# Spreading the rows of B and C over 128 partitions: DMA and TensorE broadcasts replaced by staged rows and GpSimd partition broadcasts

## Chip, cores and metric

One Trainium2 chip, all 8 cores, each with its own share of the work and no traffic between cores. The metric is the device time of the slowest core in microseconds (us). All arrays are float32.

## What is computed

Cut to what matters here: a sequence of 640 tokens per batch entry (128 from a state-space layer, 512 of text) goes through a Mamba mixer and a routed low-rank feed-forward layer.

```python
h = concat([s4d_kernel(...), txt], axis=1)
# mixer, on layernorm(h): D = 2048 channels, N = 16 states, R = 64
u, gate = split(x @ W_in.T)
u = silu(conv4(u) + conv_b)
dt, Bm, Cm = split(u @ Wx.T, [R, R + N])           # 64 + 16 + 16 columns
dt, Bm, Cm = rmsnorm(dt), rmsnorm(Bm), rmsnorm(Cm)
delta = softplus(dt @ Wdt.T + dt_bias)
state = exp(delta_t * A) * state + (delta_t * u_t) * B_t       # [channel, state n]
y_t = sum_n state[:, n] * C_t[n]
h = h + ((y + u * D_param) * silu(gate)) @ W_out.T
h = h + routed_ffn(layernorm(h))                   # 64 experts, top 16
```

## The kernel before, in words

Two cores share a batch entry. Each holds 640 token slots (TOK) in two halves of 320: the "warm" half, of which the scan needs only the end state, and the "full" half, whose outputs the core writes. The program is three blocks with a barrier of all engines between them: `front_part` (the S4 kernel, layer norm, the projection to u, convolution, SiLU, the product with W_x, the three RMS norms), `scan_part` and `output_part`.

**Slots.** In each half the first 131 slots (LATE_SLOTS) depend on the S4 rows and are worked out late; the rest, "early", is ready sooner. `ssmT` holds the 96 rows dt, B and C by token. Its early slots are written when `rms(EARLY)` has run (semaphore `ssm_ok` 1), its late slots by `rms(LATE)` at the very end of the front block (L556). The spreading splits each half at slot 134 (BC_LATE): 186 early slots and 134 late ones.

**What is spread.** In the scan each of the 16 chunks of 128 channels runs 16 states, 256 steps in all. Step k = 16c + n needs row n of B and of C on all 128 partitions: `b_bc` (640 slots of each row, in the tensor raw_bc) and `c_bc` (the 320 full slots). They are spread once and used by all chunks.

- Early slots: SP stores them to a DRAM scratch `bc_scr` (L252), waits for the landing and reads them back with DMAs whose source is repeated for all 128 partitions (`load_bc`, L117 and L118): seven groups of states (BC_FROM), three DMAs each, five groups at the end of the front block and two at the start of the scan block.
- Late slots: in the scan block TensorE multiplies `ssmT` by a one-row selector (`spread_bc`, L1046 for B, L1047 for C), and the result is copied from PSUM: states 0 to 11 by VectorE (`copy_bc`, L967) ahead of the first step, states 12 to 15 by ScalarE (L841) during steps 1 to 7.

**The steps.** GpSimd makes `drive` = du x b_bc[n] (L910), one state at a time for k = 0 and 1, then two at a time into a ring of six; `du` of the next chunk is its L892. ScalarE makes two exponentials (L834, L836). VectorE runs `warm` (L936, a multiply with a sum), `scan` (L943) and `product` (L949, state x c_bc), and once a chunk `spans` (L922, L927; in chunk 0 also du, L926). TensorE adds the products into `y_ps` (L1074) and does the gate projection (L1008), the step projection (L1001) and the output units. At the start of the scan block the order of VectorE is: 10 states copied, `spans(0)`, two states copied, `warm(0)`. GpSimd waits before each drive for du, for the DMA group of that state and for its late copies. SP issues `load_bc` of the last two groups, then the gate weights `w_g`.

**End of the front block.** TensorE computes WARM_PRODUCTS products (L662) whose results nobody reads, from the write of x_ok on. The weight chunks `w_u` (512 KB) come through a ring of three; SP's order is load of chunk 27, store of the early rows, loads of chunks 28 to 31, and `load_bc`. GpSimd has nothing to do in the front block after its S4 work (L400).

## Time and profile before

| what | value |
|---|---|
| time, median of 3 runs | 743.05 us (738.75 to 765.32) |
| the profiled execution | 739.01 us |
| its span, core 5, the slowest | 737.2 us (cores 729.8 to 737.2) |
| time outside the span | 739.01 - 737.2 = 1.8 us |
| busy: VectorE, TensorE, GpSimd, ScalarE | 87%, 86%, 54%, 56% |
| front block / scan block / output block start | 0 / 203.6 us / about 664 us |

The trace is of core 5, in us from its first instruction. A busy share is a mean over the whole span; what a part of the start of the scan is worth is read from the instructions around it.

### The profile page before, as it was taken

What the parts mean: (1) busy time and instruction counts of PE and PEld (TensorE: products, weight loads), DVE (VectorE), ACT (ScalarE), POOL (GpSimd) and SP (SyncE); (2) the same over time, 40 slices, a digit from 0 to 9 for tenths busy, and PEclk for the clock granted to TensorE, in tenths of its full rate; (3) what the DMA queues carried; (4) which work ended last, traced back from release to release, by engine and by line L of the source; (5) the groups of instructions that cost most, each with busy time, mean ns of one, the idle gap of its engine ahead of it and who ended that gap; (6) DMA issues with size and microseconds to landing.
All of it is one profiled execution on the core that took longest, in us unless ns stands there. A gap on an engine that the chain in (4) does not pass through costs nothing. (4 is left out here: it accounts for less than half of the span.)

```text
span 737.2 us, 8940 instructions; the slowest of 8 cores (729.8 to 737.2 us)
## 1 busy us (share of the span) xinstructions
PE 632.1 (86%) x2278; PEld 334.0 (45%) x2278; DVE 643.4 (87%) x1463; ACT 410.1 (56%) x882; POOL 395.8 (54%) x168
## 2 busy tenths in 40 slices
PE   2999989999878768879779889898889789997897
PEld 2734444479554334334334344354344345453543
DVE  5999998359579999999999999999999999996732
ACT  2740113224337777777678678678678668761210
POOL 0180000000038987977988888878878878861100
PEclk9999999999898898688899999899999789999999
DMA  8222322158780024000000020200002200005301
GB/s 247 78 78 79 94 58 85 58 145 232 141 186 8 31 86 146 31 32 0 31 31 1 31 79 11 87 32 1 30 18 85 101 1 29 1 1 176 128 29 43
DMA packets 24740, 50.87 MB, mean 69 GB/s; under 512 B 5104, under 2 KB 12720, under 8 KB 24304
## 3 DMA queue, kind: packets, MB, share of 16 engines
q1 hardware_dynamic: 23968, 47.72, 21.7%
q10 hardware_dynamic: 720, 2.58, 1.2%
q8 instruction: 18, 0.29, 0.2%
q14 instruction: 34, 0.28, 0.1%
HBM read 48.40 MB, written 1.88 MB: 68 GB/s over the span
## 5 line engine op out<-in xcount | busy, mean ns | idle before, releaser
L910 POOL TENSOR_TENSOR drive<-du,raw_bc 128x1280 f32<-128x1280 f32 (+1 forms) x129 | 340.9, 2660 | 197.6 <-DVE du L926 162.1
L943 DVE TENSOR_TENSOR_SCAN state<-full_decay,s,drive 128x320 f32<-128x320 f32 x256 | 226.3, 884 | 0.1
L834 ACT ACTIVATE warm_decay<-span,a_par 128x320 f32<-128x320 f32 x256 | 135.6, 530 | 109.4 <-DVE s4T L936 97.3
L1074 PE MATMUL y_ps<-prod,ident 128*128 128x320 f32 x256 | 107.6, 510 | 38.9 <-DVE prod L949 38.8
L836 ACT ACTIVATE full_decay<-span,a_par 128x320 f32<-128x320 f32 x256 | 131.3, 513 | 0.0
L936 DVE SCALAR_TENSOR_TENSOR s4T<-warm_decay,drive 128x320 f32<-128x320 f32 x256 | 122.0, 476 | 5.5 <-ACT warm_decay L834 4.2
L594 PE MATMUL u_ps<-xnT,w_place 128*128 128x512 f32 (+1 forms) x304 | 114.5, 537 | 1.3 <-ACT raw_bc L277 1.2
L1074 PEld LDWEIGHTS y_ps<-prod,ident 128*128 128x128 f32 x256 | 44.3, 203 | 104.9 <-DVE prod L949 88.9
L1008 PE MATMUL dt_ps<-xnT,w_g_sb 128*128 128x320 f32 x256 | 91.5, 439 | 0.0
L594 PEld LDWEIGHTS u_ps<-xnT,w_place 128*128 128x128 f32 x304 | 54.5, 199 | 57.9 <-issue 54.2
L1032 PE MATMUL unit_ps<-w_place,u_all 128*128 128x512 f32 (+1 forms) x168 | 72.9, 604 | 0.0
L1074 PE MATMUL y_ps<-w_place,ident 128*128 128x320 f32 x128 | 53.7, 504 | 11.5 <-DVE w_place L949 11.5
L949 DVE TENSOR_TENSOR prod<-state,c_bc 128x320 f32<-128x320 f32 x128 | 62.5, 488 | 0.0
L1074 PE MATMUL y_ps<-s4T,ident 128*128 128x320 f32 x128 | 53.7, 505 | 10.2 <-DVE s4T L949 10.2
L1008 PEld LDWEIGHTS dt_ps<-xnT,w_g_sb 128*128 128x128 f32 x256 | 49.4, 194 | 20.8 <-issue 1.4
L892 POOL TENSOR_TENSOR du<-span,u_all 128x640 f32<-128x640 f32 x15 | 31.7, 2110 | 37.6 <-DVE span L922 37.6
L277 ACT COPY raw_bc<-u_ps 128x512 f32<-128x512 f32 x16 | 9.3, 586 | 72.4 <-PE u_ps L594 72.4
L548 DVE SCALAR_TENSOR_TENSOR u_all<-raw_bc,conv_w,u_all 128x378 f32<-128x378 f32 (+1 forms) x96 | 46.2, 547 | 0.2
L1074 PEld LDWEIGHTS y_ps<-w_place,ident 128*128 128x128 f32 x128 | 24.1, 211 | 42.3 <-DVE w_place L949 32.2
L1074 PEld LDWEIGHTS y_ps<-s4T,ident 128*128 128x128 f32 x128 | 24.6, 213 | 39.4 <-DVE s4T L949 28.9
L949 DVE TENSOR_TENSOR w_place<-state,c_bc 128x320 f32<-128x320 f32 x64 | 31.3, 489 | 0.0
L949 DVE TENSOR_TENSOR s4T<-state,c_bc 128x320 f32<-128x320 f32 x64 | 31.3, 488 | 0.0
(240 smaller groups left out, 759.0 us busy)
## 6 DMA issues: line engine op xcount, KB each, us to landing
w_place<-in_w_u SPq DMA_DIRECT2D x32, 512.0 KB, 3.8
w_g_sb<-in_w_g SPq DMA_DIRECT2D x16, 512.0 KB, 3.6
w_place<-in_w_out SPq DMA_DIRECT2D x4, 1280.0 KB, 9.2
w_place<-in_w_out SPq DMA_DIRECT2D x3, 1024.0 KB, 6.0
w_place<-in_rows ACTq DMA_DIRECT2D x4, 512.0 KB, 9.1
w_a_sb<-in_w_a SPq DMA_DIRECT2D x1, 2048.0 KB, 12.2
w_b_sb<-in_w_b SPq DMA_DIRECT2D x1, 2048.0 KB, 18.4
raw_bc<-bc_scr SPq DMA_DIRECT2D x4, 372.0 KB, 9.2
```

The costliest lines, as they stand in the source:

```text
L548: dve.scalar_tensor_tensor(out=u, in0=r, scalar=tap, in1=u, op0=ALU.mult, op1=ALU.add).then_inc(counter, 1)
L594: last = pe.matmul(out, w_u[:, j % RING_W, m, :], columns[:, m, :], start=(m == 0), stop=(m == KC - 1))
L834: act.activation(warm_decay, span[:, c % 2, rest], ACT.Exp, scale=a_par[:, k:k + 1]).then_inc(wexp_ok, 1)
L836: act.activation(full_decay[k % 2], span[:, c % 2, step], ACT.Exp, scale=a_par[:, k:k + 1]).then_inc(fexp_ok, 1)
L892: pool.tensor_tensor(du[:, c % 2], span[:, c % 2, both_steps], u_all[:, c], ALU.mult).then_inc(du_ok, 1)
L910: pool.tensor_tensor(drive[:, k % RING_U:k % RING_U + many], du[:, c % 2].unsqueeze(1).broadcast_to([P, many, TOK]), b_bc[:, n:n + many], ...
L936: dve.scalar_tensor_tensor(out=junk, in0=warm_decay, scalar=1.0, in1=drive[:, k % RING_U, 0:WARM], op0=ALU.mult, op1=ALU.mult, accum_out=s ...
L943: dve.tensor_tensor_scan(state[k % 2], full_decay[k % 2], drive[:, k % RING_U, WARM:], s0[:, k % N:k % N + 1], ALU.mult, ALU.add).then_inc ...
L949: dve.tensor_tensor(prod[k % RING_C], state[k % 2], c_bc[:, k % N], ALU.mult).then_inc(prod_ok, 1)
L1008: mm = pe.matmul(g_ps, w_g[:, c % 2, m, :], xnT[:, m, WARM - HS:WARM - HS + FULL], start=(m == 0), stop=(m == KC - 1))
L1032: mm = pe.matmul(unit_ps[to], u_all[:, c, WARM + P * i:WARM + P * i + n], w_out[half][:, c - GROUPS[g][0], :], start=(g == 0 and c == GROU ...
L1074: pe.matmul(y_ps, ident[:], prod[k % RING_C], start=False, stop=(n == N - 1)).then_inc(sum_ok, 1)
```

## The change

The DRAM scratch, its broadcast DMAs and twelve of the sixteen TensorE spreads go. Rows are staged instead on partitions 0, 32, 64 and 96 (row 4g + q on partition 32q) by `stage_bc`, two small DMAs for four states, straight from `ssmT`. GpSimd's `partition_broadcast` then copies one staged row to all 128 partitions: for each state one for B and one for C.

- Early slots: eight staging DMAs by SP between the weight chunks 27 and 28; in the front block GpSimd waits for all eight and issues 32 broadcasts (372 elements for B, 186 for C).
- Late slots: states 0 to 3 as before by TensorE and VectorE, with no copies after `spans(0)`; states 4 to 15 from six staging DMAs at the head of SP's scan block. GpSimd spreads states 4 to 9 (12 broadcasts, 268 and 134 elements) ahead of the first drive, and states 10 and 11, 12 and 13, 14 and 15 behind the drives of steps 2-3, 4-5 and 6-7, after a wait for that drive.
- ScalarE copies nothing. WARM_PRODUCTS goes from 4 to 2. `ssm`, `ssm_t`, `ssm_r` move within their room to make place for the staged rows.

```diff
@@ -67,8 +67,8 @@
 SILU_TEXT = {11: (0, 1, 2), 12: (3, 4), 13: (5,), 14: (6,)}
 S4_ROOT_AFTER, S4_TRANSPOSE_AFTER, S4_COPY_AFTER = 10, 12, 13
 MS_EARLY_AT, SQUARES_EARLY_AT, ROOTS_EARLY_AT, RMS_EARLY_BEFORE, BC_EARLY_AFTER = 4, 2, 4, 6, 11
-WARM_PRODUCTS = 4
-BC_FRONT, BC_ACT = 5, 12
+WARM_PRODUCTS = 2
+BC_COPIED, BC_FIRST, STAGED = 4, 10, 4
 CST_S4 = 6
 LATE_SLOTS = HS + PAD
 BC_LATE = LATE_SLOTS + PAD
@@ -78,7 +78,6 @@
 GROUPS = (range(0, 5), range(5, 9), range(9, 14), range(14, DC))
 SPACING, COPY_AFTER = (2, 2, 1), (2, 2, 1)
 O_UNITS = ((0, 0), (0, 1), (None, 2), (1, 0), (1, 1))
-BC_FROM = (0, 1, 2, 4, 6, 8, 12)
...
 RING_W = 3
@@ -108,14 +107,12 @@
     return t.rearrange("p (x t) -> p x t", x=2)
 
 
-def load_bc(eng, a, keep, first, last):
-
-    rows, slots = halves_of(a["bc_scr"]), slice(BC_LATE, WARM)
-    for g in range(first, last):
-        lo, hi = BC_FROM[g], (*BC_FROM[1:], N)[g]
-        for x in range(2):
-            eng.dma_start(keep["b_bc"][:, lo:hi, WARM * x + BC_LATE:WARM * x + WARM], rows[lo:hi, x, slots].partition_broadcast(P)).then_inc(keep["bc_ld"][g], DMA)
-        eng.dma_start(keep["c_bc"][:, lo:hi, slots], rows[N + lo:N + hi, 1, slots].partition_broadcast(P)).then_inc(keep["bc_ld"][g], DMA)
+def stage_bc(eng, b_rows, c_rows, stage, g, done):
+
+
+    n = slice(STAGED * g, STAGED * g + STAGED)
+    for rows, to in ((b_rows, stage[0]), (c_rows, stage[1])):
+        eng.dma_start(to[0:P:P // STAGED, g], rows[n]).then_inc(done, DMA)
 
 
 def front_part(nc, a, sem, keep):
...
-        ssm, ssm_t, ssm_r = (room_r[0:RBC, 2 * TOK + TOK * x:2 * TOK + TOK * (x + 1)] for x in range(3))
+        ssm, ssm_t, ssm_r = (room_r[0:RBC, TOK * x:TOK * (x + 1)] for x in range(3))
...
+        EARLY_ROW = WARM - BC_LATE
+        stage = (room_r[:, 3 * TOK:3 * TOK + STAGED * 2 * EARLY_ROW].rearrange("p (g x t) -> p g x t", g=N // STAGED, x=2),
+                 swp0[:].rearrange("p h v -> p (h v)")[:, 0:STAGED * EARLY_ROW].rearrange("p (g t) -> p g t", g=N // STAGED))
...
+        st_ld = sem("st_ld")
...
@@ -249,14 +252,13 @@
                 load_wu(j)
                 if j == DC + BC_EARLY_AFTER:
                     sp.wait_ge(ssm_ok, 1)
-                    sp.dma_start(halves_of(a["bc_scr"])[:, :, BC_LATE:], halves_of(ssmT[R:RBC, :])[:, :, BC_LATE:]).then_inc(keep["bc_st"], DMA)
+                    for g in range(N // STAGED):
+                        stage_bc(sp, halves_of(ssmT[R:R + N])[:, :, BC_LATE:], ssmT[R + N:RBC, WARM + BC_LATE:], stage, g, st_ld)
 
                 for x in range(2):
                     if j == S4_AFTER[x] + RING_W:
                         store_s4(x)
                         load_s4(x)
-            sp.wait_ge(keep["bc_st"], DMA)
-            load_bc(sp, a, keep, 0, BC_FRONT)
 
...
@@ -399,6 +401,12 @@
             link(pool.tensor_scalar(s["q2r"], s["mr"], -2.0, 1.0, ALU.mult, ALU.mult))
             link(pool.tensor_scalar(s["q2i"], s["mi"], -2.0, 1.0, ALU.mult, ALU.mult))
             pool.sem_inc(q_ok, 1)
+
+            pool.wait_ge(st_ld, DMA * 2 * N // STAGED)
+            for n in range(N):
+                g, q = divmod(n, STAGED)
+                pool.partition_broadcast(halves_of(keep["b_bc"][:, n])[:, :, BC_LATE:], stage[0][32 * q:32 * q + 1, g])
+                pool.partition_broadcast(keep["c_bc"][:, n, BC_LATE:], stage[1][32 * q:32 * q + 1, g])
 
...
@@ -721,17 +729,16 @@
         STEPS = DC * N
 
 
-        bc_mm, bc_cp, bc_cp_act = sem("bc_mm"), sem("bc_cp"), sem("bc_cp_act")
-        BC_RING = 4
-        bc_ps = lambda n: (y_bank, *state_bank, unit_ps)[n % BC_RING if n < BC_ACT else BC_RING - 1]
+        bc_mm, bc_cp, bc_pl, st_ld = sem("bc_mm"), sem("bc_cp"), sem("bc_pl"), [sem(f"st_late{g}") for g in range(N // STAGED)]
+        bc_ps = lambda n: (y_bank, *state_bank, unit_ps)[n]
         late = slice(0, BC_LATE)
...
-        b_part = lambda n: (halves_of(b_bc[:, n])[:, :, late], halves_of(bc_ps(n)[:, 0:2 * BC_LATE]))
-        c_part = lambda n: (c_bc[:, n, late], bc_ps(n)[:, 2 * BC_LATE:3 * BC_LATE])
-        BC_COPY = {2 * x + 1: n for x, n in enumerate(range(BC_ACT, N))}
-        BC_SPREAD = {2 * x: n for x, n in enumerate(range(BC_ACT, N)) if x}
-
+        b_part = lambda n: halves_of(b_bc[:, n])[:, :, late]
+        c_part = lambda n: c_bc[:, n, late]
+        stage = (keep["w_place"][:, 0:STAGED * 2 * BC_LATE].rearrange("p (g x t) -> p g x t", g=N // STAGED, x=2),
+                 keep["w_place"][:, STAGED * 2 * BC_LATE:STAGED * 3 * BC_LATE].rearrange("p (g t) -> p g t", g=N // STAGED))
...
+        BC_AFTER = {n: range(BC_FIRST + n - 2, BC_FIRST + n) for n in range(2, N - BC_FIRST + 2, 2)}
 
...
@@ -764,7 +771,8 @@
                              ).then_inc(wo_ld[x], DMA)
 
 
-            load_bc(sp, a, keep, BC_FRONT, len(BC_FROM))
+            for g in range(BC_COPIED // STAGED, N // STAGED):
+                stage_bc(sp, halves_of(ssmT[R:R + N])[:, :, late], ssmT[R + N:RBC, WARM:WARM + BC_LATE], stage, g, st_ld[g])
             sp.dma_start(w_g[:, 0], a["w_g"][0]).then_inc(wg_ld[0], DMA)
...
@@ -835,11 +843,6 @@
-            def copy_bc(n):
-                act.wait_ge(bc_mm, n + 1)
-                for to, values in (b_part(n), c_part(n)):
-                    act.copy(to, values).then_inc(bc_cp_act, 1)
-
...
                 at, (g, x, i) = j % len(O_UNITS), units[j]
@@ -865,8 +868,6 @@
                     k = N * c + n
                     if k + 1 < STEPS:
                         factors(k + 1)
-                    if k in BC_COPY:
-                        copy_bc(BC_COPY[k])
...
+            def spread_bc(n):
+                g, q = divmod(n, STAGED)
+                pool.wait_ge(st_ld[g], 2 * DMA)
+                pool.partition_broadcast(b_part(n), stage[0][32 * q:32 * q + 1, g]).then_inc(bc_pl, 1)
+                pool.partition_broadcast(c_part(n), stage[1][32 * q:32 * q + 1, g]).then_inc(bc_pl, 1)
+
+            for n in range(BC_COPIED, BC_FIRST):
+                spread_bc(n)
             for c in range(DC):
                 for n in range(N):
                     k = N * c + n
                     if n == 0:
                         pool.wait_ge(du_ok, c + 1)
-                    if c == 0 and n in BC_FROM:
-                        pool.wait_ge(keep["bc_ld"][BC_FROM.index(n)], 3 * DMA)
 
                     many = 1 if k < 2 else 2
                     if many == 2 and n % 2:
                         continue
-                    if c == 0 and n < BC_ACT:
+                    if c == 0 and n < BC_COPIED:
                         pool.wait_ge(bc_cp, 2 * (n + many))
-                    elif c == 0:
-                        pool.wait_ge(bc_cp_act, 2 * (n + many - BC_ACT))
+                    if c == 0:
+                        done = BC_AFTER[n - 2][-1] + 1 if n - 2 in BC_AFTER else BC_FIRST if n <= 2 else N
+                        pool.wait_ge(bc_pl, 2 * (done - BC_COPIED))
                     need(pool, scan_ok, k + many - RING_U)
                     pool.tensor_tensor(drive[:, k % RING_U:k % RING_U + many], du[:, c % 2].unsqueeze(1).broadcast_to([P, many, TOK]),
                                        b_bc[:, n:n + many], ALU.mult).then_inc(drive_ok, many)
+                    if c == 0:
+                        for other in BC_AFTER.get(n, ()):
+                            pool.wait_ge(drive_ok, n + many)
+                            spread_bc(other)
                     if n == SPANS_AT + 2 and c + 1 < DC:
                         steps_times_u(c + 1)
...
@@ -963,17 +975,15 @@
             dve.memset(span[:, 1, WARM - 1:WARM], 0.0).then_inc(sc_set, 1)
             def copy_bc(n):
                 dve.wait_ge(bc_mm, n + 1)
-                for to, values in (b_part(n), c_part(n)):
-                    dve.tensor_copy(to, values).then_inc(bc_cp, 1)
+                dve.tensor_copy(b_part(n), halves_of(bc_ps(n)[:, 0:2 * BC_LATE])).then_inc(bc_cp, 1)
+                dve.tensor_copy(c_part(n), bc_ps(n)[:, 2 * BC_LATE:3 * BC_LATE]).then_inc(bc_cp, 1)
 
...
-            for n in range(BC_ACT - 2):
+            for n in range(BC_COPIED):
                 copy_bc(n)
             spans(0)
-            for n in range(BC_ACT - 2, BC_ACT):
-                copy_bc(n)
+            dve.wait_ge(bc_cp, 2 * BC_COPIED)
             warm(0)
-            dve.wait_ge(bc_cp, 2 * BC_ACT)
             for c in range(DC):
                 for n in range(N):
                     k = N * c + n
...
-                        pe.wait_ge(bc_cp_act, 2 * (N - BC_ACT))
+                        pe.wait_ge(bc_cp, 2 * BC_COPIED)
...
@@ -1036,11 +1046,7 @@
 
             def spread_bc(n):
 
-                if BC_RING <= n <= BC_ACT:
-                    pe.wait_ge(bc_cp, 2 * (n - (BC_RING if n < BC_ACT else 1) + 1))
-                elif n > BC_ACT:
-                    pe.wait_ge(bc_cp_act, 2 * (n - BC_ACT))
-                elif n == BC_RING - 1:
+                if n == BC_COPIED - 1:
                     pe.wait_ge(dl_cp, 2)
...
                 pe.matmul(halves_of(bc_ps(n)[:, 0:2 * BC_LATE]), row(n), halves_of(ssmT[:])[:, :, late], start=True, stop=True)
...
-            for n in range(BC_RING - 1):
+            for n in range(BC_COPIED):
                 spread_bc(n)
             step_product(FULL_SLOTS, 1)
-            for n in range(BC_RING - 1, BC_ACT + 1):
-                spread_bc(n)
-            pe.wait_ge(bc_cp, 2 * BC_ACT)
+            pe.wait_ge(bc_cp, 2 * BC_COPIED)
             for c in range(DC):
                 for n in range(N):
                     k = N * c + n
-                    if k in BC_SPREAD:
-                        spread_bc(BC_SPREAD[k])
...
@@ -1382,8 +1384,6 @@
                 keep[name] = sbm(name, shape)
             keep["one"] = keep["ones"][:, 0:1]
             keep["b_bc"] = keep["raw_bc"][:].rearrange("p (n t) -> p n t", n=N)[:, :, 0:TOK]
-            keep["bc_st"] = sem("bc_st")
-            keep["bc_ld"] = [sem(f"bc_ld{g}") for g in range(len(BC_FROM))]
             front_part(nc, a, sem, keep)
```

## Rows read from the trace of the kernel before

**Rows 1.** The page: the span.
```profile
span 737.2 us, 8940 instructions; the slowest of 8 cores (729.8 to 737.2 us)
```

**Rows 2.** Groups by line, VectorE, 262 to 640 us; columns as in the page.
```profile
L943 DVE TENSOR_TENSOR_SCAN state<-full_decay,s,drive 128x320 f32<-128x320 f32 x215 | 190.1, 884 | 0.0
L936 DVE SCALAR_TENSOR_TENSOR s4T<-warm_decay,drive 128x320 f32<-128x320 f32 x216 | 102.9, 476 | 3.0 <-ACT warm_decay L834 3.0
```

**Rows 3.** Timeline, end of the front block: start us, us, engine, line; idle and releaser.
```profile
197.19 6.14 PE L662 MATMUL u_ps<-xnT,w_place 128*128 128x512 f32 x8
...
200.12 0.49 DVE L556 SCALAR_TENSOR_TENSOR ssmT<-w_place,rms_w 96x262 f32<-96x262 f32 x1
...
203.66 0.06 DVE L962 MEMSET span<- 128x1 f32 x1 [3.05 <-PEq L126]
```

**Rows 4.** Timeline of core 3, the same place.
```profile
202.73 0.06 DVE L962 MEMSET span<- 128x1 f32 x1 [0.56 <-PEq L126]
```

**Rows 5.** Timeline, DMA issues of SP in the front block.
```profile
173.57 0.66 SPq L252 DMA_DIRECT2D bc_scr<-ssmT  x1
...
175.49 7.59 SPq L228 DMA_DIRECT2D w_place<-in_w_u  x4
```

**Rows 6.** DMA issues by line: count, KB each, median us to landing.
```profile
s_scr<-c_bc SPq DMA_DIRECT2D x8, 64.0 KB, 2.7
...
bc_scr<-ssmT SPq DMA_DIRECT2D x1, 46.5 KB, 4.6
```

**Rows 7.** Timeline, start of the scan block.
```profile
205.92 0.44 DVE L967 COPY raw_bc<-y_ps 128x268 f32<-128x268 f32 x1 [2.17 <-PE y_ps L1047]
...
206.84 1.00 ACT L812 ACTIVATE sp_tmp<-sp_tmp,ones 128x320 f32<-128x320 f32 x2
...
213.46 0.82 DVE L922 SCALAR_TENSOR_TENSOR span<-span,sp_tmp 128x640 f32<-128x640 f32 x1
...
214.31 0.82 DVE L926 TENSOR_TENSOR du<-span,u_all 128x640 f32<-128x640 f32 x1
```

**Rows 8.** Line 967: durations ns min/median/max.
```profile
L967 DVE COPY raw_bc<-state x6: 412/438/440, 206.5 to 215.8; 128x268 f32<-128x268 f32 x6
L967 DVE COPY c_bc<-state x6: 286/288/291, 206.9 to 216.1; 128x134 f32<-128x134 f32 x6
```

**Rows 9.** Timeline, VectorE: the first steps, warm(0), (2), (5) and (10).
```profile
217.31 0.49 DVE L936 SCALAR_TENSOR_TENSOR s4T<-warm_decay,drive 128x320 f32<-128x320 f32 x1 [0.36 <-POOL drive L910]
...
221.20 0.49 DVE L936 SCALAR_TENSOR_TENSOR s4T<-warm_decay,drive 128x320 f32<-128x320 f32 x1 [0.71 <-issue]
...
227.31 0.49 DVE L936 SCALAR_TENSOR_TENSOR s4T<-warm_decay,drive 128x320 f32<-128x320 f32 x1 [1.23 <-ACT warm_decay L834]
...
235.29 0.47 DVE L936 SCALAR_TENSOR_TENSOR s4T<-warm_decay,drive 128x320 f32<-128x320 f32 x1
```

**Rows 10.** Groups by line and shape, GpSimd: busy us, mean ns.
```profile
L910 POOL TENSOR_TENSOR drive<-du,raw_bc 128x1280 f32<-128x1280 f32 x127 | 337.5, 2674 | 35.5 <-DVE state L943 35.5
...
L910 POOL TENSOR_TENSOR drive<-du,raw_bc 128x640 f32<-128x640 f32 x2 | 3.5, 1758 | 162.1 <-DVE du L926 162.1
...
L383 POOL TENSOR_TENSOR t_s_p<-s_in 128x128 f32<-128x128 f32 x4 | 1.8, 455 | 17.2 <-DMA s_in<-in_s_in 17.0
...
L399 POOL TENSOR_SCALAR t_s_q2r<-t_s_mr 128x128 f32<-128x128 f32 x1 | 0.3, 343 | 0.1
```

**Rows 11.** Timeline, GpSimd and VectorE at the same time.
```profile
44.11 2.43 DVE L471 SCALAR_TENSOR_TENSOR w_place<-u_all 128x2048 f32<-128x2048 f32 x1
...
44.47 2.39 POOL L383 TENSOR_TENSOR t_s_p<-t_s_gi,t_s_inr 128x128 f32<-128x128 f32 x1
```

**Rows 12.** Line 383: durations ns, first and last start; what it waited for.
```profile
L383 POOLq MODIFY_POOL_CONFIG  x2: 11/11/11, 0.7 to 0.8; - x2
...
  DMA s_in<-in_s_in: 17.0, 1
```

**Rows 13.** Line 369: ScalarE's table load.
```profile
L369 ACT ACT_TABLE_LOAD  x1: 1283/1283/1283, 194.5 to 194.5; - x1
```

## The prediction

> **What bounds the kernel now.** I read the page first, then the groups by line, then the chain that ended last, and last the timeline around the two places that the change touches. The span is 737.2 us [rows 1] and the profiled execution took 739.01, so 1.8 us lie outside it and stay. In the steady scan VectorE is the limit: its scan and warm instructions follow one another with almost no idle time in 378 us (0.0 us ahead of 215 scans, 3.0 us ahead of 216 warms) [rows 2], and a step takes (235.29 - 227.31) / 5 = 1.60 us [rows 9]. Nothing of the change reaches chunks 1 to 15, so only three stretches can move: the end of the front block, the way from the scan block's start to warm(0), and steps 0 to 10.
>
> At the end of the front block the last useful instruction is VectorE's L556, which ends at 200.12 + 0.49 = 200.61 [rows 3]. The scan block begins at 203.66, after 3.05 us of idle time put down to TensorE's sequencer: the four unread products began at 197.19 and took 6.14 us, to 203.33 [rows 3]. On core 3 the same gap is 0.56 us [rows 4]; that is what the barrier costs when the products are not late.
>
> From 203.66 to warm(0) at 217.31 [rows 9] are 13.65 us. VectorE copies ten states (first copy at 205.92) and only then starts spans(0) at 213.46, though ScalarE's last input for it was there at 207.84 [rows 7]. du is ready at 214.31 + 0.82 = 215.13 [rows 7], GpSimd makes drive(0), and warm(0) starts 2.2 us after du. From warm(0) to warm(10) are 17.98 us [rows 9], against 16.0 for ten steps of 1.60: 0.71 us are idle ahead of warm(2), where GpSimd has only just made drives 2 and 3, and 1.23 ahead of warm(5), where ScalarE was late [rows 9].
>
> **The change part by part.**
>
> *Two unread products fewer.* 6.14 / 4 = 1.54 us each [rows 3], so they end at 197.19 + 3.1 = 200.3, before VectorE's 200.61. The next block then starts 0.56 us after VectorE, as on core 3 [rows 4], at 201.2: -2.5 us. This needs GpSimd to have finished too, which had nothing to do here before.
>
> *The broadcasts, one price.* No row shows one. Two-input operations of GpSimd give 455 ns for 128 elements and 2674 ns for 1280 [rows 10], so 1.93 ns an element over a fixed 0.21 us. The one-input operation took 343 ns for 128 [rows 10], (343 - 210) / 128 = 1.0 ns an element over the same fixed part. A broadcast reads one row and writes one stream, so I take the one-input price: B and C of a state cost 0.58 + 0.40 = 0.98 us early (372 and 186 elements) and 0.48 + 0.34 = 0.82 late (268 and 134). From above I take the two-input price, 1.50 and 1.20; from below nothing, as if all were hidden.
>
> *Early slots.* SP issues eight small DMAs where one stood. The one took 0.66 us of SP at 173.57, and the next weight load waited until 175.49 [rows 5]; at 0.5 us each SP is free at about 177.6, so one weight chunk leaves 2 us later. It has a ring of three ahead of it, so I count nothing; uncovered it would cost up to 2 us. Small transfers of this kernel landed in 2.7 to 4.6 us [rows 6], so the last is there at about 181.5. Then 16 x 0.98 = 15.7 us of GpSimd, to 197.2, ahead of 200.6 by 3.4 us: hidden. At 1.50 they end at 206.2 (landing at 182.2), and the block ends at 206.8 instead of 203.66: +3.1.
>
> *Start of the scan block*, counted from its barrier. SP's six DMAs (0.55 us each) land about 3 us after issue, so states 4 to 7 are there at 4.1 and 8 and 9 at 5.2. GpSimd: 4 x 0.82 = 3.3, to 7.4; two more, to 9.0. VectorE: the first copy comes 205.92 - 203.66 = 2.26 after the barrier as now, four states of 0.438 + 0.288 = 0.73 us [rows 8] end at 5.2, spans and du take 215.13 - 213.46 = 1.67, so du is ready at 6.9. GpSimd is later, and the drive leaves at 9.0 + 0.1; with the 2.1 us from du to warm(0), warm(0) is at 11.1 against 13.65: -2.5. From below du alone decides: 6.9 + 2.1 = 9.0, -4.6. From above (landing at 5.7, then 6 x 1.20) it is 15.0: +1.4. What is late next is no longer VectorE's copying but GpSimd's queue: the twelve broadcasts stand ahead of drive(0) in it, and VectorE waits for that drive.
>
> *Steps 0 to 10.* Three times, two states' broadcasts (4 instructions, 1.64 us) stand between two drives of 2.67 us [rows 10]; queued behind them are the drives of the steps that VectorE wants next. A pair costs GpSimd 4.3 us, VectorE only 3.2. From warm(0): warm(2) at 3.9 as now, warm(4) at 8.2, warm(6) at 12.5, warm(8) at 16.8, and warm(10) 3.2 later at 20.0, against 17.98: +2.0. From below, with the broadcasts free and the ScalarE wait gone with its copies: 3.9 + 12.8 = 16.7, -1.3. From above (2.4 us a pair): +4.4. After step 8 GpSimd runs ahead again.
>
> *ScalarE's eight copies* and TensorE's spreads in steps 2 to 6 go; both lay beside VectorE but for the 1.23 us ahead of warm(5), which lies inside the new waits for drives, so nothing more is counted. The broadcast DMAs go from queues nobody waits for at that place. The moved rooms of ssm, ssm_t and ssm_r cost nothing.
>
> **Sum.** -2.5 - 2.5 + 2.0 = -3.0 us: 739.0 becomes 736.0 for the profiled execution. The median shown is 743.05, 4.0 above it, so I forecast 740.0. The bounds: -2.5 - 4.6 - 1.3 = -8.4 (734.6) and +3.1 + 1.4 + 4.4 = +8.9 (752). A measurement of this kernel can tell about 2%, 14.9 us, from no change.
>
> **Rivals.**
>
> *GpSimd must change its code between broadcasts and TENSOR_TENSOR* (ends slower). Its sequencer ran two MODIFY_POOL_CONFIG at 0.7 us, ahead of its first TENSOR_TENSOR, and the engine then sat 17.0 us to the landing of its input [rows 12]. So some code is set up for these operations; whether the broadcast's code is resident beside it no row shows. If it is not, one change hides in the idle time of the front block, but the scan block has seven on its path: ahead of drive(0), and there and back around each of the three groups between drives. Price of one: at least the 11 ns recorded, at most the 16.6 us in which it was hidden [rows 12]; ScalarE's load of a function table, the nearest thing with a duration, takes 1.28 us [rows 13]. At 1.28 the seven cost 9 us, 749. At 4.6, the geometric middle of 1.28 and 16.6, they cost 32 us: 772. From (14.9 + 3.0) / 7 = 2.6 us each the kernel is slower by over 2%. For it: the two instructions, and that each change would lie where GpSimd has no lead. Against: the records of 11 ns, and that the row shows only one pair for all of GpSimd's work.
>
> The Trainium skill (GPSIMD Engine Reference, Instruction dispatch) says that the first call after new code is put in pays about 6 us with no instruction shown for it. The trace cannot contradict that, as the only such place lies under the 17.0 us wait [rows 12]; by that figure, an estimate, seven changes cost 42 us and the time would be 782.
>
> *Broadcasts and VectorE block each other, or broadcasts cost as much as two-input operations* (still within 2%). A GpSimd operation of 128 elements took 2.39 us beside VectorE's two-input L471 of 2.43 [rows 11], where it takes 0.455 alone [rows 10]. If the broadcasts of the front block wait like that for each convolution instruction, they run at half pace until 194 and end near 203, and the 2.5 us of the first part are lost; with the dear price everywhere it is the upper bound, 752.
>
> The Trainium skill (SBUF — State Buffer, Who interferes with whom) holds that VectorE with two SBUF inputs and a GpSimd read exclude each other for a whole instruction, so VectorE would be held up as much; the rows agree for GpSimd's side. By it the convolutions would lose about as many instructions of 0.5 us as lie beside them, some 5 us: 745.
>
> *A gain of over 2%* needs 14.9 us, more than the 8.4 that the bound from below gives; it would need a further wait of the start to fall that I do not see.
>
> **Chances.** The forecast 0.43; blocking or dear broadcasts 0.11; code changes 0.42, of which 0.01 at a price under 2.6 us; a large gain 0.04. So faster 0.04, within 2% 0.55, slower 0.41. The likeliest case alone reaches from 734.6 to 752. For eight in ten the range takes in the code changes up to about 6.6 us each (740 + 46 = 786): 733 to 786.
>
> **What would show it.** Right: the scan block starts 0.6 us after L556; du is ready about 7 us after it, warm(0) at about 11; warm(2), (4), (6), (8) lie 4.3 us apart and wait for GpSimd; broadcasts of about 0.4 to 0.6 us. Wrong: MODIFY_POOL_CONFIG between drives with GpSimd idle for microseconds behind them and VectorE waiting for a drive (the code changes); a scan block that starts late with GpSimd as the last engine (dear broadcasts); convolutions longer than 0.42 us (blocking). Chunks 1 to 15 should be as before.

## The result, and the profile after

The changed kernel takes 788.67 us (median of 4 runs, 787.08 to 792.17) against 743.2 to 743.5 for the kernel before in its larger samples; the ratio is 1.0651, 95% interval 1.0566 to 1.0736. Ratios are taken over executions in which neither half of the chip ran at a lower clock, and this one had only two such of the kernel before, 738.75 and 743.05 us; against 743.2 it would be 1.061. It is slower by some 45 us, where 740.0 was forecast and 786 was the upper end of the range. The profiled execution took 792.17 us; it is told of core 1, the slowest. Views below are of the slowest core of their execution unless another is named.

```profile
span 790.4 us, 8879 instructions; the slowest of 8 cores (780.2 to 790.4 us)
```

First the place where nothing should have moved: VectorE's groups by line between 330 and 700 us, which answer to [rows 2].

```profile
L955 DVE TENSOR_TENSOR_SCAN state<-full_decay,s,drive 128x320 f32<-128x320 f32 x211 | 186.3, 883 | 0.0
L948 DVE SCALAR_TENSOR_TENSOR s4T<-warm_decay,drive 128x320 f32<-128x320 f32 x211 | 100.2, 475 | 3.0 <-ACT warm_decay L842 3.0
```

883 and 475 ns with 0.0 and 3.0 us idle, as before. The steady scan is untouched, so the loss lies ahead of it. The next view is GpSimd's timeline over the start of the scan block (start us, us, engine, line, operation; in brackets the idle time ahead and what ended it).

```profile
211.69 0.45 POOL L899 PARTITION_BROADCAST c_bc<-w_place  x1
219.14 5.43 POOL L918 TENSOR_TENSOR drive<-du,raw_bc 128x640 f32<-128x640 f32 x3 [7.00 <-issue]
230.34 0.60 POOL L898 PARTITION_BROADCAST raw_bc<-w_place  x1 [5.77 <-issue]
...
239.48 2.87 POOL L918 TENSOR_TENSOR drive<-du,raw_bc 128x1280 f32<-128x1280 f32 x1 [7.47 <-issue]
248.07 0.60 POOL L898 PARTITION_BROADCAST raw_bc<-w_place  x1 [5.72 <-issue]
...
256.47 2.44 POOL L918 TENSOR_TENSOR drive<-du,raw_bc 128x1280 f32<-128x1280 f32 x1 [6.75 <-issue]
264.70 0.60 POOL L898 PARTITION_BROADCAST raw_bc<-w_place  x1 [5.80 <-issue]
...
273.82 2.87 POOL L918 TENSOR_TENSOR drive<-du,raw_bc 128x1280 f32<-128x1280 f32 x1 [7.46 <-issue]
```

Seven holes, one at each place where the operation changes from broadcast to TENSOR_TENSOR or back: 7.00, 5.77, 7.47, 5.72, 6.75, 5.80 and 7.46, together 46.0 us, none put down to another engine. "issue" is the word for a time in which the engine waited for nothing that the profile shows. The source views of lines 918 and 898 show what stands there on GpSimd's sequencer (durations ns min/median/max, first and last start).

```profile
L918 POOLq MODIFY_POOL_CONFIG  x8: 129/129/129, 212.0 to 266.3; - x8
```
```profile
L898 POOLq MODIFY_POOL_CONFIG  x6: 1/1/1, 224.8 to 259.1; - x6
```

Fourteen records, a pair to a hole, of 129 and 1 ns: the records mark the code changes and do not hold their price. A further pair stands at 51.5 us, ahead of the early broadcasts of L408, where GpSimd then waits 127.0 us for its input. VectorE has no lead to live on. Its timeline (du, the first warm, and the warms behind the first two groups), then the view of waits between 200 and 290 us (engine and line, waited for: us, times, longest):

```profile
214.82 0.82 DVE L938 TENSOR_TENSOR du<-span,u_all 128x640 f32<-128x640 f32 x1
...
220.80 0.49 DVE L948 SCALAR_TENSOR_TENSOR s4T<-warm_decay,drive 128x320 f32<-128x320 f32 x1 [4.43 <-POOL drive L918]
...
242.44 0.49 DVE L948 SCALAR_TENSOR_TENSOR s4T<-warm_decay,drive 128x320 f32<-128x320 f32 x1 [14.48 <-issue]
...
259.00 0.49 DVE L948 SCALAR_TENSOR_TENSOR s4T<-warm_decay,drive 128x320 f32<-128x320 f32 x1 [13.27 <-issue]
```
```profile
DVE s4T L948 <- issue: 42.6, 4, 14.5
...
POOL drive L918 <- issue: 28.7, 4, 7.5
...
POOL raw_bc L898 <- issue: 17.3, 3, 5.8
```

VectorE runs the two steps for which a pair of drives exists and then sits 13 to 14.5 us until the next pair: two code changes less the work that it still had. Its 42.6 us over four waits (the first of them 0.36) and the 4.43 ahead of warm(0) are 47.0 us, about the time lost. The two places at the front are smaller. VectorE's timeline at the end of the front block on core 1, which answers to [rows 3], and on core 3, to [rows 4]; then the granted clock of the same stretches on both (window, length, busy us of PE, PEld, DVE, ACT, POOL with their instructions, PEclk, DMA share, GB/s), and for the kernel before the window behind the barrier of its slowest core:

```profile
203.94 0.49 DVE L564 SCALAR_TENSOR_TENSOR ssmT<-w_place,rms_w 96x262 f32<-96x262 f32 x1
205.32 0.06 DVE L974 MEMSET span<- 128x1 f32 x1 [0.89 <-PEq L123]
...
209.50 0.44 DVE L978 COPY raw_bc<-y_ps 128x268 f32<-128x268 f32 x1 [4.09 <-PE y_ps L1053]
```
```profile
202.68 0.06 DVE L974 MEMSET span<- 128x1 f32 x1 [0.70 <-PEq L123]
...
204.94 0.44 DVE L978 COPY raw_bc<-y_ps 128x268 f32<-128x268 f32 x1 [2.17 <-PE y_ps L1053]
...
208.35 0.82 DVE L938 TENSOR_TENSOR du<-span,u_all 128x640 f32<-128x640 f32 x1
```
```profile
200.00:205.00 5.00, 4.60 (x8) 2.00 (x8) 2.06 (x5) 1.29 (x4) 0.00 (x0) 0.50 0.00 0
205.00:210.00 5.00, 4.71 (x10) 3.12 (x11) 0.59 (x4) 2.73 (x7) 2.43 (x7) 0.50 0.05 10
```
```profile
202.00:206.00 4.00, 3.36 (x16) 2.56 (x17) 1.15 (x6) 2.48 (x7) 0.99 (x3) 1.00 0.02 5
```
```profile
204.00:208.00 4.00, 4.00 (x19) 2.69 (x18) 1.90 (x6) 3.50 (x9) 0.00 (x0) 1.00 0.47 126
```

The gap at the barrier fell to 0.89 and 0.70 us, as forecast. But on core 1 the granted clock is 0.50 (1.2 GHz) through the first spreads, and the first copy comes 4.18 us after the barrier instead of 2.26; on core 3, and on core 5 of the kernel before behind its four products, it is 1.00 (2.4 GHz), and core 3 has its copy at 2.26. On five of the eight cores the first copy is as late as on core 1. In the kernel before it was 2.26 on all eight.

To add up, I take four times of each profiled execution as the median of its eight cores: when the last useful VectorE instruction of the front block ends; the gap to the scan block's start; warm(0) after that start; warm(10) after warm(0). Their sum says when warm(10) starts.

| kernel | front ends | gap | warm(0) | warm(10) | sum | against before | measured ratio |
|---|---|---|---|---|---|---|---|
| before | 199.5 | 2.6 | 13.7 | 17.9 | 233.6 | | 1 |
| after | 202.9 | 0.9 | 16.3 | 59.1 | 279.3 | +45.7 | 1.0651 |
| all twelve ahead of drive(0) | 204.8 | 0.7 | 21.7 | 16.6 | 243.9 | +10.3 | 1.0095 |
| one code set | 205.6 | 0.8 | 10.4 | 20.9 | 237.7 | +4.1 | 1.0026 |
| before + one pair | 201.3 | 2.4 | 13.7 | 30.7 | 248.0 | +14.4 | 1.0151 |
| early part alone | 201.8 | 3.0 | 13.7 | 18.1 | 236.6 | +3.0 | 1.0056 |
| late part alone, one code set | 198.6 | 2.7 | 11.0 | 21.1 | 233.4 | -0.2 | 1.0006 |
| one code set, four products | 202.7 | 2.8 | 10.3 | 20.9 | 236.6 | +3.0 | 1.0043 |
| split late states | 201.1 | 2.5 | 11.1 | 19.3 | 233.9 | +0.3 | 0.9995 |
| ScalarE copies | 201.2 | 2.1 | 9.6 | 16.7 | 229.6 | -4.0 | 0.9957 |
| before, two products | 201.2 | 0.4 | 13.7 | 18.4 | 233.7 | +0.1 | 1.0006 |

The first column moves by 1 to 2 us between executions of like kernels, so the sums carry that error. The gap and warm(0) repeat to a few tenths; warm(10) moves by 0.6 between kernels that are alike there (17.9 to 18.4). The change's 45.7 us agree with the 45 us of the medians, and 41.3 of them lie between warm(0) and warm(10). Against the same kernel with one code set, warm(0) comes 5.9 us later and the steps to warm(10) take 38.3 us more: six changes of 6.4 us between drives, and one ahead of drive(0).

### The profile page after: what moved, and what is told of

It reads as the page before. It is cut to its first block and busy times, and to the rows that moved or that the text cites. A ratio compares the mean times of both kernels' runs of the same rounds, so it can differ in the third digit from the quotient of the medians.

```text
span 790.4 us, 8879 instructions; the slowest of 8 cores (780.2 to 790.4 us)
## 1 busy us (share of the span) xinstructions
PE 642.3 (81%) x2226; PEld 336.2 (43%) x2226; DVE 642.8 (81%) x1447; ACT 408.9 (52%) x874; POOL 422.0 (53%) x224
## 5 line engine op out<-in xcount | busy, mean ns | idle before, releaser
L1076 PE MATMUL y_ps<-prod,ident 128*128 128x320 f32 x256 | 111.0, 524 | 64.9 <-DVE prod L961 64.8
L948 DVE SCALAR_TENSOR_TENSOR s4T<-warm_decay,drive 128x320 f32<-128x320 f32 x256 | 121.6, 475 | 50.6 <-issue 42.6
L1018 PE MATMUL dt_ps<-xnT,w_g_sb 128*128 128x320 f32 x256 | 94.8, 453 | 0.0
L408 POOL PARTITION_BROADCAST raw_bc<-w_place x16 | 12.0, 750 | 127.0 <-DMA t_swp<-ssmT 127.0
L1018 PEld LDWEIGHTS dt_ps<-xnT,w_g_sb 128*128 128x128 f32 x256 | 51.7, 202 | 22.7 <-issue 4.1
L556 DVE SCALAR_TENSOR_TENSOR u_all<-raw_bc,conv_w,u_all 128x378 f32<-128x378 f32 (+1 forms) x96 | 48.4, 568 | 0.2
L1011 PE MATMUL dt_ps<-ssmT,w_dt 64*128 64x320 f32 x62 | 31.2, 589 | 0.6 <-PEq L123 0.6
## 6 DMA issues: line engine op xcount, KB each, us to landing
w_a_sb<-in_w_a SPq DMA_DIRECT2D x1, 2048.0 KB, 12.7
```

Of the source, the lines that this page charges most:

```text
L556: dve.scalar_tensor_tensor(out=u, in0=r, scalar=tap, in1=u, op0=ALU.mult, op1=ALU.add).then_inc(counter, 1)
L948: dve.scalar_tensor_tensor(out=junk, in0=warm_decay, scalar=1.0, in1=drive[:, k % RING_U, 0:WARM], op0=ALU.mult, op1=ALU.mult, accum_out=s ...
L1018: mm = pe.matmul(g_ps, w_g[:, c % 2, m, :], xnT[:, m, WARM - HS:WARM - HS + FULL], start=(m == 0), stop=(m == KC - 1))
L1076: pe.matmul(y_ps, ident[:], prod[k % RING_C], start=False, stop=(n == N - 1)).then_inc(sum_ok, 1)
```

## The experiments

The main theory is the code changes; the clock behind fewer unread products and the broadcasts beside the front block's convolutions are two smaller ones. In the expectations that use letters, A is the code changes, C the clock and D the convolutions.

**All twelve late states ahead of the first drive.** One code change stays on the path, six go, and no operation is dropped.

```diff
-BC_COPIED, BC_FIRST, STAGED = 4, 10, 4
+BC_COPIED, BC_FIRST, STAGED = 4, 16, 4
```

> The changed kernel with all twelve late states spread by GpSimd ahead of the first drive (24 broadcasts, none between drives). Theory A (each change between broadcasts and TENSOR_TENSOR stops GpSimd for 5.8 to 7.5 us): six of the seven changes in the scan block go, about 38 us; twelve more broadcasts (some 4.4 us by the 0.74 us per state of the changed kernel) stand ahead of drive(0). Expected 788.7 - 38 + 4 = about 755 us, GpSimd idle for 7 us once, ahead of drive(0). Theory B (the broadcasts themselves, or their sharing of the memory with VectorE, are what costs): the same number of broadcasts runs, so the time stays at 785 to 792 us.

Measured 750.96 us, ratio 1.0095 (1.0062 to 1.0128). GpSimd's timeline at the place:

```profile
221.72 0.45 POOL L899 PARTITION_BROADCAST c_bc<-w_place  x1
229.86 18.82 POOL L918 TENSOR_TENSOR drive<-du,raw_bc 128x640 f32<-128x640 f32 x8 [7.69 <-issue]
```

One hole of 7.69 us, then eight drives without one. From the changed kernel 37.7 us are gone with six changes: 6.3 us each. The six states spread earlier add 4.4 us ahead of warm(0) and take 4.3 off the steps (by the row of one code set), so they cancel; the expectation of 755 counted only the first.

**One code set named by hand.** The set of GpSimd code that holds both operations is loaded once, behind the S4 work, where GpSimd has nothing to do. No other instruction differs.

```diff
             pool.sem_inc(q_ok, 1)
+            from concourse import library_config
+            pool.load_library(library_config.all_libraries[10])
```

```profile
221.32 5.88 POOL L920 TENSOR_TENSOR drive<-du,raw_bc 128x640 f32<-128x640 f32 x3 [2.76 <-DVE du L940]
227.30 0.57 POOL L900 PARTITION_BROADCAST raw_bc<-w_place  x1
...
229.07 2.88 POOL L920 TENSOR_TENSOR drive<-du,raw_bc 128x1280 f32<-128x1280 f32 x1
232.05 0.57 POOL L900 PARTITION_BROADCAST raw_bc<-w_place  x1
...
233.80 2.45 POOL L920 TENSOR_TENSOR drive<-du,raw_bc 128x1280 f32<-128x1280 f32 x1
```

The same broadcasts and drives, in the same order and with the same waits, follow without a hole. The source view of the loading line shows what is left, one pair of records 150 us before it matters:

```profile
L405 POOLq MODIFY_POOL_CONFIG  x2: 11/11/11, 54.3 to 54.3; - x2
```

The broadcasts last as long as before (0.57 and 0.45 us). 788.67 - 744.79 = 43.9 us for seven changes, 6.3 each. This settles the main cause: it is neither the broadcasts' own time nor their waits.

**One tiny broadcast in the kernel before.** Eight elements, read by nobody, behind the drive of steps 2 and 3; every copy and DMA stays.

```diff
+                    if c == 0 and n == 2:
+                        pool.wait_ge(drive_ok, 4)
+                        pool.partition_broadcast(probe_row[:], ones[0:1, 0:8]).then_inc(pb_ok, 1)
```

> The kernel before, with one added broadcast of 8 elements to a scratch row behind the drive of steps 2 and 3 of chunk 0; nothing else. Theory A: it brings two changes of code, there and back, 5.8 + 7.5 = 13.3 us at a place where GpSimd has a lead of about 0.7 us: 12 to 13 us slower than before, 755 us where before is 743. Theory B: a broadcast of 8 elements costs well under 1 us: no difference (743).

Measured 756.84 us, ratio 1.0151 (1.0106 to 1.0196), which is 11.2 us. GpSimd's timeline:

```profile
228.68 0.28 POOL L915 PARTITION_BROADCAST probe_row<-ones  x1 [5.94 <-issue]
235.73 13.40 POOL L911 TENSOR_TENSOR drive<-du,raw_bc 128x1280 f32<-128x1280 f32 x5 [6.77 <-issue]
```

0.28 us of work and 12.7 us of holes; in the table warm(10) comes 12.8 us later. The price is made without the rest of the change.

**The same probe where GpSimd is ahead**, in chunk 8 behind the drive of steps 8 and 9 (`if c == 8 and n == 8`).

> The kernel before, with the same one broadcast of 8 elements as in e3, but behind the drive of step 8 of chunk 8, where GpSimd runs ahead of VectorE by the ring (it waits for scans there). Two changes, 13 us. Theory A: the lead of some four steps (6.4 us) hides half: 6 to 8 us slower than before, 750. If a change cost the same wherever it stands, 756 as in e3.

Measured 753.83 us, ratio 1.0130 (1.0078 to 1.0182), 9.7 us. GpSimd's timeline:

```profile
457.20 0.28 POOL L915 PARTITION_BROADCAST probe_row<-ones  x1 [5.51 <-DVE state L947]
465.13 5.29 POOL L911 TENSOR_TENSOR drive<-du,raw_bc 128x1280 f32<-128x1280 f32 x2 [7.65 <-issue]
```

13.2 us of holes cost 9.7 by the ratio, whose interval reaches from 5.8 to 13.5 us, and the trace agrees with its middle: VectorE waits once for a drive here, 9.5 us. So the drives already made cover some 3.7 us, a little over two steps of 1.60, where four steps were expected. (The first hole bears the name of VectorE's scan, but with 5.51 us it is as long as those put down to "issue".) A lead in the steady scan cannot hide a pair of changes.

**Four unread products in the changed kernel** (`WARM_PRODUCTS = 4`).

> The changed kernel with four unread products instead of two. Theory C (the two products that the change takes away are what had raised TensorE's clock for the next block): the granted clock of the first 10 us of the scan block goes from 0.63 back to 1.00, VectorE's first copy comes 2.2 us after the barrier instead of 4.2, and du is ready 7 us after it instead of 10.3; the block itself starts up to 2.5 us later, so the total stays within 2 us of 788.7. If the clock is not the cause, the first copy stays at 4.2 us after the barrier.

Measured 791.70 us, ratio 1.0636 (1.0601 to 1.0672). That is 3.0 us above the changed kernel where at most 2 were expected; the ratios' intervals overlap, so no difference is shown. The first copy is back at 2.27 us and du at 6.5, but the gap is 3.2 instead of 0.9, and warm(0) comes at 17.2 us since it waits for GpSimd, whose code change follows its broadcasts. What the clock gives is hidden there.

**The early part alone**: the changed front block (staging DMAs, 32 broadcasts) with the late slots of the kernel before; core of the edit against before:

```diff
-            load_bc(sp, a, keep, 0, BC_FRONT)
+            pool.wait_ge(st_ld, DMA * 2 * N // STAGED)
+            for n in range(N):
+                ...
+                pool.partition_broadcast(halves_of(keep["b_bc"][:, n])[:, :, BC_LATE:], stage[0][32 * q:32 * q + 1, g])
+                pool.partition_broadcast(keep["c_bc"][:, n, BC_LATE:], stage[1][32 * q:32 * q + 1, g])
...
-            load_bc(sp, a, keep, BC_FRONT, len(BC_FROM))
```

> Early slots by staged rows and GpSimd broadcasts in the front block, scan block and four unread products as before. The changes of code are two: one in the front block's idle time and one ahead of drive(0), while GpSimd waits for du anyway (11.5 us after the barrier). Theory A (a change costs only where GpSimd is not waiting anyway): no microsecond from it, warm(0) still 13.65 us after the barrier. Theory D (broadcasts and the two-input convolution instructions block each other): the late convolutions' 30 instructions take 15.6 us instead of 12.5 and the block ends 3 to 4 us later: 746 to 747 us where before is 743. Against D: the same 743 as before, or less, as the broadcast DMAs are gone.

Measured 748.60 us, ratio 1.0056 (1.0027 to 1.0086): 4.2 us slower. The convolutions of VectorE in its groups by line, 160 to 205 us (busy us, mean ns), of the kernel before and of this one, and then of this one between 181 and 197 us alone, where its broadcasts run (180.8 to 197.9 us on this core, core 3):

```profile
L548 DVE SCALAR_TENSOR_TENSOR u_all<-raw_bc,conv_w,u_all 128x262 f32<-128x262 f32 x46 | 19.2, 485 | 0.0
L545 DVE TENSOR_SCALAR u_all<-raw_bc,conv_w,conv_b 128x262 f32<-128x262 f32 x14 | 5.1, 409 | 0.0
```
```profile
L556 DVE SCALAR_TENSOR_TENSOR u_all<-raw_bc,conv_w,u_all 128x262 f32<-128x262 f32 x45 | 21.2, 537 | 0.0
L553 DVE TENSOR_SCALAR u_all<-raw_bc,conv_w,conv_b 128x262 f32<-128x262 f32 x14 | 6.6, 511 | 0.0
```
```profile
L556 DVE SCALAR_TENSOR_TENSOR u_all<-raw_bc,conv_w,u_all 128x262 f32<-128x262 f32 x13 | 7.8, 660 | 0.0
L553 DVE TENSOR_SCALAR u_all<-raw_bc,conv_w,conv_b 128x262 f32<-128x262 f32 x6 | 3.6, 647 | 0.0
```

45 x 52 ns + 14 x 102 ns = 3.8 us more on VectorE, at the place where the front block's end hangs on it. The means of 537 and 511 ns mix two kinds: ahead of the broadcasts the same core has 485 and 409 ns, as before; beside them 660 (554 to 750) and 647. The kernel before has 484 and 409 ns on its core 3 between 181 and 197 us, so the slowing goes with the broadcasts and not with that part of the block. From the early RMS norm to the block's last instruction it takes 31.4 us (median of the cores) instead of 28.2; in the six other traces without early broadcasts it takes 28.0 to 29.5.

The change of code ahead of drive(0) is in this version too: its two records, of 11 ns, stand at 209.5 us, while GpSimd waits for du until 221.1. warm(0) is at 13.65 as before, so this change cost nothing, as expected.

**The late part alone, one code set, four products**: the front block of before, the scan block of the change.

> Early slots by the DRAM scratch and DMAs as before, four unread products as before, late slots as in the changed kernel (four by TensorE, twelve by GpSimd, six interleaved), with the one code set that holds broadcasts and TENSOR_TENSOR. Theory D: no convolution is slowed, the 30 instructions take 12.5 us. By the stretches measured with one code set, warm(0) 10.3 us after the barrier (13.65 before) and warm(10) 20.9 us after it (18.0 before): -3.4 + 2.9 = -0.5, so 742.5, no difference from before.

Measured 744.02 us, ratio 1.0006 (0.9974 to 1.0037). du is ready 6.47 us after the barrier and warm(0) starts at 11.00; warm(10) follows 21.09 later. Between 160 and 205 us the convolutions are at 485 and 409 ns again, and the stretch that took 31.4 us takes 28.0. So the loss of 3 to 4 us belongs to the early broadcasts, and the late part, relieved of code changes, shows no gain: 2.65 us won ahead of warm(0), 3.2 given back between the drives.

**One code set and four products** in the changed kernel.

> The changed kernel with one code set and four unread products instead of two. Theory C (the clock): the barrier comes 3.2 us after the last VectorE instruction of the front block instead of 0.8, and in exchange du is ready 6.5 us after the barrier on every core, where with two products it was 10 on the cores with the lower clock. Path to warm(0): 3.2 + 10.3 against 0.8 + 12.3: +0.4 us, so 745, no difference from 744.8 that can be told.

Measured 746.59 us, ratio 1.0043 (1.0023 to 1.0064), beside 1.0026 with two products. Two products were 1.8 us faster (744.79 against 746.59), but the intervals overlap, so no difference is shown.

**Two products in the kernel before** (`WARM_PRODUCTS = 2`, nothing else).

> Kernel before with two unread products in place of four, nothing else. If the clock falls after fewer products (as seen in the changed kernel): barrier gap 0.8 us in place of 2.6, granted clock about half after the barrier, first copy at 4.2 us in place of 2.26, du later by 2 to 7 us; in sum 0 to 5 us slower than before. Without an effect of the clock: 1.8 us faster.

Measured 744.76 us, ratio 1.0006 (0.9978 to 1.0034). The gap fell to 0.35 to 0.54 us, 2.2 less, and yet nothing was won. On six cores the first copy comes at 2.26 to 2.43, but on cores 0 and 1 at 3.78 and 4.18, with du 3.3 to 3.7 us late. VectorE's timeline on core 1, the slowest, and the granted clock there:

```profile
205.10 0.06 DVE L962 MEMSET span<- 128x1 f32 x1 [0.54 <-PEq L126]
...
209.28 0.44 DVE L967 COPY raw_bc<-y_ps 128x268 f32<-128x268 f32 x1 [4.09 <-PE y_ps L1047]
```
```profile
202.00:206.00 4.00, 3.70 (x6) 1.43 (x5) 2.15 (x7) 0.33 (x1) 0.00 (x0) 0.50 0.92 194
206.00:210.00 4.00, 4.00 (x10) 2.48 (x10) 0.64 (x2) 2.95 (x8) 0.00 (x0) 0.50 0.59 131
```

In part a miss: a late first copy was expected as the rule and shows on two cores of eight. The slowest core sets the time, so two late cores can take the gain back; that they did is argued from this one execution and not shown, as cores differ by some us anyway and a gain of 1.6 us lies inside the interval. The table's median hides them.

**A version drawn from these runs, with GpSimd**: early slots by DMA, four products, one code set; VectorE copies late states 0 to 5, GpSimd spreads 6 to 11 ahead of the first drive and none between drives, ScalarE copies 12 to 15.

```diff
-BC_COPIED, BC_FIRST, STAGED = 4, 10, 4
+BC_COPIED, BC_ACT, STAGED = 6, 12, 4
...
-                    if c == 0:
-                        for other in BC_AFTER.get(n, ()):
-                            pool.wait_ge(drive_ok, n + many)
-                            spread_bc(other)
```

> A version drawn from the runs so far: early slots by DMA as before (no broadcast beside the convolutions), four unread products, one code set; VectorE copies late states 0 to 5 ahead of spans(0), GpSimd spreads 6 to 11 ahead of the first drive (none between drives), ScalarE copies 12 to 15 in the steps as before. If the causes are the ones found (code changes, broadcasts beside the convolutions, broadcasts between drives), du is ready about 9 us after the barrier and warm(0) at 11 (13.65 before), warm(10) 17.9 after it as before: 2.5 us faster than before, ratio 0.9965. If broadcasts beside VectorE's copies cost as well, no difference from before.

Measured 742.75 us, ratio 0.9995 (0.9975 to 1.0014): the expected 0.9965 lies outside. du at 8.84 and warm(0) at 11.06 came as expected; warm(10) came 19.3 us after it, not 17.9. The traces show what it waits for: ScalarE's exponentials, which stand behind ScalarE's copies, and these behind TensorE's spreads. On core 0 VectorE waits 4.9 us for ScalarE and ScalarE 4.6 for the spreads, and warm(10) comes 21.8 us after warm(0); on core 1 they are 0.9 and 0.6, and it comes after 17.6. Why the spreads come late on some cores stays open.

**A version without GpSimd**: the kernel before, but VectorE copies late states 0 to 3 and ScalarE 4 to 15, of which 4 to 8 ahead of its first exponentials and 9 to 11 behind them.

```diff
+            for n in range(BC_DVE, 9):
+                copy_bc(n)
...
+            for n in range(9, BC_ACT):
+                copy_bc(n)
...
-            for n in range(BC_ACT - 2):
+            for n in range(BC_DVE):
```

> Kernel before with no GpSimd broadcast at all; VectorE copies late states 0 to 3, ScalarE copies 4 to 15 (4 to 8 before factors(0), 9 to 11 after). If what the change bought at the start of the scan was only the shorter copying of VectorE, the same comes without GpSimd: warm(0) at about 10 us after the barrier, warm(10) at about 30 against 31.5 before, 1 to 1.5 us faster (ratio 0.998). If ScalarE's copies then hold up its exponentials, warm(10) is as late as before and nothing is gained.

Measured 738.91 us, ratio 0.9957 (0.9930 to 0.9983), the only version below 1 with its whole interval, and faster than both kernels. VectorE's timeline on core 1, the slowest:

```profile
204.71 0.06 DVE L966 MEMSET span<- 128x1 f32 x1 [1.88 <-PEq L126]
...
211.28 0.82 DVE L930 TENSOR_TENSOR du<-span,u_all 128x640 f32<-128x640 f32 x1
...
214.30 0.49 DVE L940 SCALAR_TENSOR_TENSOR s4T<-warm_decay,drive 128x320 f32<-128x320 f32 x1 [1.46 <-ACT warm_decay L834]
```

In the median of the cores warm(0) is 9.59 us behind the barrier and warm(10) 16.71 later (19.6 on this core, which waits 4.3 us for ScalarE): 26.3 where the kernel before has 31.5. The time fell by 3.2 us by the ratio, where 1 to 1.5 were expected. Most of what the change sought was to be had from a half-idle ScalarE.

## Why the prediction was wrong

**The step that failed** is the sum itself, "-2.5 - 2.5 + 2.0 = -3.0 us", which holds no term for changing GpSimd's code. The rival on record named the mechanism and its seven places; both are confirmed, by the seven holes, by their going with one loading instruction, and by their coming with one tiny broadcast. It was given 0.42 beside 0.43, and so not the first place, because the records of [rows 12] last 11 ns and only one pair was there for all of GpSimd's work. Neither argument was sound: the records after last 1 and 129 ns and holes of 5.7 and 7 us stand behind them, and the work before held no broadcast to change to. The pair of [rows 12] lay in 17.0 us of idle time and could say nothing of the price.

**The rival's price** of 4.6 us, a geometric middle of two bounds far apart, was too low: 5.7 to 5.8 us into the broadcasts and 6.8 to 7.5 back, 6.3 on the path. 740 + 7 x 6.3 = 784, and the 3 to 4 us of the convolutions and one more between the drives, below, make up the rest to 788.7; so the range, which ended at 6.6 us each with nothing beside it, was missed by 2.7 us. The Trainium skill (GPSIMD Engine Reference, Instruction dispatch) puts the first call after new code at about 6 us with no instruction shown for it; this trace agrees in size, with 5.7 to 7.5. By that rule the prediction had 782, the nearest of the times that it worked out for its rivals.

**Early broadcasts, "hidden".** The time was near (16 states in 17 us from 178.3 to 195.3, forecast 15.7, and done before the block's end), the cost was not: the term was 0 and measured 3 to 4 us, since the broadcasts slow VectorE's convolutions. The blocking rival had this with a price of 5 us by the Trainium skill (SBUF — State Buffer, SBUF: two separate sides), which says that VectorE reading two SBUF inputs and a GpSimd read exclude each other for a whole instruction. The trace agrees in part: beside broadcasts the two-input convolutions went from 485 to 660 ns, in the median to 737 and at most to 750, so what was added stayed below the 0.68 us of the shortest broadcast; and the one-input TENSOR_SCALAR was slowed as well, from 409 to 647.

**Two products fewer, "-2.5".** The gap did fall, by 1.7 to 2.2 us. In the kernel before the time shows no gain from it (1.0006, 0.9978 to 1.0034); with two products the changed kernel was 3.0 us ahead of four, and with one code set 1.8, neither clear of the intervals. So 2.5 us are not seen in the kernel before, and what is left is open. What the step had no term for is the clock, which on some cores stays at 0.50 for the first spreads and puts du up to 3.9 us later.

**Start of the scan, "warm(0) at 11.1 vs 13.65".** Right once the code changes are out: 10.4 to 11.0, and du at 6.47 where the clock is full, against the forecast 6.9. As changed, 16.3.

**Steps 0 to 10, "+2.0".** Mis-sized by one: without code changes +3.0 and +3.2. GpSimd's groups by shape give the broadcasts' price (busy us, mean ns), here of the changed kernel:

```profile
L408 POOL PARTITION_BROADCAST raw_bc<-w_place x16 | 12.0, 750 | 127.0 <-DMA t_swp<-ssmT 127.0
L409 POOL PARTITION_BROADCAST c_bc<-t_swp x16 | 9.1, 570 | 0.0
L898 POOL PARTITION_BROADCAST raw_bc<-w_place x12 | 6.9, 578 | 29.6 <-issue 17.3 <-DMA w_place<-ssmT 12.3
L899 POOL PARTITION_BROADCAST c_bc<-w_place x12 | 5.4, 452 | 0.0
```

Each takes 0.1 to 0.2 us more than forecast (0.58, 0.40, 0.48, 0.34), but they overlap, so a late state costs 0.74 us from start to start where 0.82 was put. The extra microsecond is not in them. The timeline with one code set (core 3) has it: from the end of one drive to the start of the next pass 1.87, 1.85 and 1.86 us around the three groups, where 1.64 was put: the four broadcasts take 1.63 us, 0.10 stand ahead of them, where GpSimd waits for the drive, and 0.14 behind; and the drives behind them take 2.88, 2.45 and 2.89 us where 2.67 was put each. Together that is 0.9 us: warm(4), (6) and (8) follow 4.75, 4.30 and 4.75 us apart, not 4.3.

So with its main mechanism taken out, the change is what the other terms say and no gain: +1.9 us by the ratio (1.0026), where -3.0 was summed.

## What to carry to other kernels

When a change brings a kind of operation that an engine has not run yet, look for its code or configuration records and count the places where the kinds alternate. A record's own duration is no price, least of all where its shadow is covered by another wait; the price is the hole behind it. Of PARTITION_BROADCAST and TENSOR_TENSOR, the two kinds seen here, keep one in a stretch without lead, or name one code set for both in idle time. And before work goes to a third engine to relieve the critical one, ask whether a half-idle engine that already does that very operation can take it.

## What the runs showed of the hardware

- A change of GpSimd's code between PARTITION_BROADCAST and TENSOR_TENSOR cost 5.5 to 5.9 us into the broadcast and 6.8 to 7.7 back, also for an eight-element broadcast; its records lasted 1 to 129 ns. Loaded once as a set that holds both, no hole was left.
- A partition broadcast took 452 ns for 134 elements and 569 for 268; two in a row overlapped, 0.74 us from one pair's start to the next.
- Broadcasts beside convolutions slowed a two-input instruction from 485 to 660 ns in the mean and a one-input one from 409 to 647 (early part alone, core 3), and were slowed themselves: 0.68 us for 372 elements and 0.50 for 186 where VectorE stood idle (187.3 to 190.5 us), 0.80 and 0.62 beside convolutions.
- The same change of code cost nothing where GpSimd waited for du anyway (early part alone), 9.5 us of VectorE's time for a pair in the steady scan, and 12.8 for a pair at the start of the scan.
- Behind two unread products in place of four, the first copy of the scan block came up to 1.9 us late on five cores of eight in the changed kernel and on two of eight in the kernel before, with the granted clock at 0.50 on the slowest core of either; behind four it was 1.00 on the core shown, and the first copy came at 2.26 us on all eight.
